# Fused mixer and experts stage: the down matmuls of an expert in two halves, in two slots

**Profiler page.** One profiled execution on the slowest core, in us unless ns is written; L12 is line 12 of the kernel. 1 busy time (PEld: TensorE's weight loads), 2 busy tenths in 40 slices (PEclk: granted clock), 3 DMA queues, 4 the chain that ended last, 5 costly groups with the idle time before them and its releaser, 6 DMA issues. The chain is left out here.

```text
span 1303.2 us, 15265 instructions
## 1 busy us (share of the span) xinstructions
PE 1008.4 (77%) x4346; PEld 590.7 (45%) x4346; DVE 1006.2 (77%) x2454; ACT 586.6 (45%) x962; POOL 521.9 (40%) x433
## 2 busy tenths in 40 slices
PE   5588878878778788787686475538778689999996
PEld 4354534434444433443343211116656346666665
DVE  6433398898999989989988878855477878877863
ACT  0123456446546546465474354313315245555552
POOL 2001165564565655656646666531150123222200
PEclk9699888789888989989998665557958879999998
DMA  6000388777976987878879889932000000000000
GB/s 191 5 1 1 92 198 195 194 180 176 219 185 172 217 194 186 207 174 212 210 185 230 196 211 237 241 86 89 1 1 1 1 1 1 9 9 9 17 10 16
DMA packets 50767, 154.93 MB, mean 119 GB/s; under 512 B 10370, under 2 KB 12260, under 8 KB 50428
## 3 DMA queue, kind: packets, MB, share of 16 engines
q1 hardware_dynamic: 45904, 149.84, 47.7%
q10 hardware_dynamic: 4780, 4.13, 1.0%
HBM read 143.46 MB, written 10.49 MB: 118 GB/s over the span
## 5 line engine op out<-in xcount | busy, mean ns | idle before, releaser
L599 POOL TENSOR_TENSOR l1c_read<-l1c_state,l1c_c 128x512 f32<-128x512 f32 x256 | 329.8, 1290 | 300.6 <-DVE l1c_state L731 282.2
L731 DVE TENSOR_TENSOR_SCAN l1c_state<-l_dec_bank,l1c_inflow 128x512 f32<-128x512 f32 x256 | 311.2, 1216 | 18.6 <-ACT l_dec_bank L872 18.4
L872 ACT ACTIVATE l_dec_bank<-l1c_lanes,l1c_a_neg 128x510 f32<-128x510 f32 x256 | 175.8, 687 | 216.1 <-DMA l1c_lanes<-scratch 108.4
L1058 PE MATMUL l_h_bank<-l0f_xc,w_l0f_w 128*128 128x512 f32 x256 | 162.9, 722 | 51.1 <-ACT l0f_hidden L890 50.6
L724 DVE TENSOR_TENSOR l1c_inflow<-l1c_lanes,l_b_bank 128x512 f32<-128x512 f32 x256 | 173.0, 676 | 22.4 <-DMA l1c_lanes<-scratch 19.8
L1066 PEld LDWEIGHTS l_fy_bank<-w_l0f_w,l0f_hidden 128*128 128x128 f32 x1024 | 138.0, 212 | 37.2 <-issue 36.0
L1066 PE MATMUL l_fy_bank<-w_l0f_w,l0f_hidden 128*128 128x128 f32 x1024 | 141.6, 297 | 4.2 <-DVE xt L749 4.2
L749 DVE SCALAR_TENSOR_TENSOR xt<-l_fy_bank,l0f_combine,xt 128x128 f32<-128x128 f32 x256 | 75.8, 338 | 65.8 <-PE l_fy_bank L1066 64.1
L890 ACT ACTIVATE l0f_hidden<-l_h_bank,w_l0f_b 128x512 f32<-128x512 f32 x128 | 86.6, 677 | 63.2 <-PE l_h_bank L1058 63.2
L1792 DVE SCALAR_TENSOR_TENSOR xt<-l_y_bank,l3c_combine,xt 128x128 f32<-128x128 f32 x256 | 72.1, 345 | 48.0 <-PE l_y_bank L1968 47.3
L995 PE MATMUL l_y_bank<-l1c_read,l1c_fold 128*32 128x512 f32 x512 | 84.3, 736 | 27.1 <-POOL l1c_read L599 27.1
(11 more groups left out here) (257 smaller groups left out, 1679.4 us busy)
## 6 DMA issues: line engine op xcount, KB each, us to landing
l1c_lanes<-scratch SPq DMA_DIRECT2D x256, 512.0 KB, 6.6
scratch<-l1c_delta SPq DMA_DIRECT2D x16, 512.0 KB, 3.1
xt<-in_x SPq DMA_DIRECT2D x8, 256.0 KB, 5.9
w_l0f_w<-in_l0f_w ACTq DMA_DIRECT2D x2, 1024.0 KB
out<-xt SPq DMA_DIRECT2D x8, 256.0 KB, 2.1
w_l3c_w<-in_l3c_w SPq DMA_DIRECT2D x3, 512.0 KB, 5.4
w_l1f_fc<-in_l1f_fc ACTq DMA_DIRECT2D x2, 256.0 KB, 3.0
w_l2c_fuse<-in_l2c_fuse SPq DMA_DIRECT2D x2, 256.0 KB, 2.9
```

The lines of the kernel that those rows point to most:

```text
L599: nc.gpsimd.tensor_tensor(read[:, u % READS, :], state[:, u % STATES, :], c_all[:, group(u) % 2, :], ALU.mult).then_inc(read_done, 1)
L731: nc.vector.tensor_tensor_scan(state[:, u % STATES, :], dec_bank[u % 2][:], inflow[:, u % DEEP, :], 0.0, ALU.mult, ALU.add).then_inc(state ...
L872: nc.scalar.activation(images(dec_bank[u % 2][:]), images(lanes[:, u % RING, 0, :]), ACT.Exp, scale=a_neg[:, j:j + 1]).then_inc(decay_read ...
L1058: nc.tensor.matmul(h_bank[:], w["l0f_w1"][:, e, f * P:(f + 1) * P], fxc[:, k, :], start=True, stop=True).then_inc(h_ready, 1)
```

**Timings so far.**

| what | value |
|---|---|
| median of 3 runs | 1305.71 us (1299.51 to 1306.64) |
| profiled execution | 1305.01 us, span 1303.2 us |
| PE busy | 1008.4 us (77%), mean granted clock 0.849 |
| DVE busy | 1006.2 us (77%) |
| ACT busy | 586.6 us (45%) |
| POOL busy | 521.9 us (40%) |
| `fy_bank` matmuls (L1066) | 141.6 us busy, 1024 records |
| `xt` adds of experts (L749) | 75.8 us busy, 256 instructions |
| scans (L731) | 311.2 us busy, 256 instructions |

**Computes.**

```python
# feed-forward of block 0: E = 8 experts, top 2; D = 128, F = 256
weights = softmax over the two best of (layernorm(x) @ wg + bg)
y = sum over e of weights[..., e] * (relu(layernorm(x) @ w1[e] + b1[e]) @ w2[e] + b2[e])
x = x + y
# mixer of block 1, for each (d, s) state channel, along the 256 tokens of an image
h_t = exp(delta_t * A) * h_(t-1) + delta_t * u_t * B_t
y_t = sum over s of h_t * C_t
```

**Change tried.** The 8 down matmuls of an expert (four tiles, two matmuls each) no longer stand together in slot 4e + 5. Those of tiles 0 and 1 stand in slot 4e + 3 and those of tiles 2 and 3 in slot 4e + 5; each half raises `fy_ready` and waits for the adds of the half before it. VectorE adds the halves in slots 4e + 4 and 4e + 6, where it did so in 4e + 6 and 4e + 7; for the last expert slots 0 and 2 of the next step take the place of slot 2 alone.

```diff
--- before.py
+++ after.py
@@ -739,7 +739,7 @@
                     norm_f.normalise(ve, c, k, tile_of(core, c), lambda i: fxn[:, i, :], fxn_ready)
 
                 def add_experts(c, k, e, h):
-                    ve.wait_ge(fy_ready, E * c + e + 1)
+                    ve.wait_ge(fy_ready, 2 * E * c + 2 * e + h + 1)
                     if e == 0:
                         have(ve, "yb", c, 1)
                     else:
@@ -767,11 +767,10 @@
                             flow_in(c + 1, 0)
                         if u == 22 and has(c, 3):
                             router.route(ve, c + 3, 1 - k, logits, logits_ready, [0])
-                        if u == 2 and has(c, 1):
-                            add_experts(c + 1, 1 - k, E - 1, 0)
-                            add_experts(c + 1, 1 - k, E - 1, 1)
-                        if u >= 6 and u % 4 >= 2 and has(c, 2):
-                            add_experts(c + 2, k, u // 4 - 1, u % 4 - 2)
+                        if u in (0, 2) and has(c, 1):
+                            add_experts(c + 1, 1 - k, E - 1, u // 2)
+                        if u >= 4 and u % 2 == 0 and has(c, 2):
+                            add_experts(c + 2, k, u // 4 - 1, u % 4 // 2)
                         if u == 3 and has(c):
                             make_over(c, 1)
                         if u == 3 and has(c, 1):
@@ -1058,10 +1057,10 @@
                     nc.tensor.matmul(h_bank[:], w["l0f_w1"][:, e, f * P:(f + 1) * P], fxc[:, k, :], start=True, stop=True
                                      ).then_inc(h_ready, 1)
 
-                def down(c, e):
+                def down(c, e, h):
                     pe.wait_ge(hidden_ready, TILES * c + FT * e + FT)
-                    wait_reuse(pe, added, CT * (E * c + e))
-                    for i in range(CT):
+                    wait_reuse(pe, added, CT * (E * c + e) + 2 * h)
+                    for i in (2 * h, 2 * h + 1):
                         for f in range(FT):
                             mm = nc.tensor.matmul(fy_bank[:, i * P:(i + 1) * P], hidden[:, (FT * e + f) % 4, i * P:(i + 1) * P],
                                                   w["l0f_w2"][:, e, f, :], start=(f == 0), stop=(f == FT - 1))
@@ -1079,7 +1078,7 @@
                         if u == 0 and has(c):
                             project_dt(c, k, 1)
                         if u == 1 and has(c, 1):
-                            down(c + 1, E - 1)
+                            down(c + 1, E - 1, 1)
                         if u in (2, 8, 19) and has(c):
                             project_bc(c, k, {2: 1, 8: 2, 19: 3}[u], 0)
                         if u in (3, 9) and has(c):
@@ -1116,8 +1115,10 @@
                             up(c + 2, k, u // 2 + 1)
                         if u == 30 and has(c, 3):
                             up(c + 3, 1 - k, 0)
+                        if u % 4 == 3 and has(c, 2):
+                            down(c + 2, u // 4, 0)
                         if u % 4 == 1 and u > 1 and has(c, 2):
-                            down(c + 2, u // 4 - 1)
+                            down(c + 2, u // 4 - 1, 1)
 
                 loop_of_steps(pe, step)
```

**After the run.**

| | before | with the change |
|---|---|---|
| median | 1306.18 us (1299.51 to 1307.96, 4 runs) | 1289.55 us (1285.71 to 1294.90, 4 runs) |
| span of the profiled execution | 1303.2 us | 1289.7 us |
| start of the first scan | 161.6 us | 146.7 us |
| from the first scan to the end of the span | 1141.6 us | 1143.0 us |

A forecast was written before the change was run, and what follows sets the result against it. It took TensorE to set the pace in the two steps without a scan and VectorE to bound the scanning steps. Sum: 1305.7 - 7 - 3 = about 1296 us; predicted 1297 us, range 1286 to 1308.

The forecast's parts named there:

- The pause is filled: Steps -2 and -1: half the down matmuls, about 0.98 us, fills TensorE's 0.78 us relu wait; expert about 3.9 us, not 4.54.
- 12 experts x 0.6 = 7 us: Ahead of the first scan: eight experts of chunk 0 and four of chunk 1 save 0.6 us each, 7 us in all.
- 17 waits for the relu: TensorE's waits between two ups for the relu to empty the one up bank: seventeen, summing to 16.7 us.
- The wait of the second half under an up: Steps without a scan: the second half's new wait for VectorE's adds, some 0.6 us, lies under an up of 1.1 us.
- While scans run: Scanning steps: VectorE has one half left to add, not two, after its wait; 0.6 us per step, about 3 us in all.
- busy all the way up to slot 14: Scanning steps: TensorE works without a pause up to slot 14, so the second half ends where the whole did.
- The way to slower: Scanning steps: waits for adds delay scans through ScalarE's decays, about 2 us per step, giving about 1315 us; slower chance 0.10.

**Why the prediction was right in direction and too small in size.**

**The main cause.** The kernel got 16.6 us faster (1306.18 to 1289.55 us, ratio 0.9871) because TensorE, which sets the pace in the two steps before any scan, pauses less between the matmuls of the experts, and because with fewer pauses its clock stays up. The first scan starts 15.0 us earlier. With halves in these two steps alone the kernel took 1288.8 us, as with the full change; with halves in the scanning steps alone it took 1304.5 us beside 1304.7 us before.

**The pause is filled: right.** The prediction said that half of the down matmuls fills the 0.78 us in which the second up waits for the relu, and that an expert would take about 3.9 us instead of 4.54. It takes 3.84 us. That the matmuls must be halved was tested: with all eight together in the earlier slot an expert took 4.55 us, and the kernel 1304.9 us.

**The clock: in no term, and this is the step that failed.** The prediction gave the stretch ahead of the first scan 12 experts x 0.6 = 7 us, and it measured 15.0 us. The two timelines of TensorE split this. The stretch from the first up of chunk 0 to the first up of chunk 1 shrank from 44.05 to 37.50 us, that from there to the matmul of the time step in slot 18 from 33.44 to 29.12 us, and that from there to the first scan from 28.32 to 24.01 us; the first up itself was 0.2 us later. About 6.2 us of it are the granted clock and about 9.0 us the pauses:

- The clock, 6.2 us by the rows that ran long. In the kernel before, the granted clock was 0.79 from 100 to 108 us and 0.57 from 139 to 147 us, where it is 1.00 with the change; eight down matmuls took 3.58 us there instead of 2.03. These two falls cost 4.95 us. The other 1.3 us are an earlier rise at the first expert, and of such a rise part can be luck: kernels that are the same up to there differed by 1.3 us. With filler matmuls of no use in the pauses of the old kernel, which filled TensorE's idle time and kept the order of its useful work, the clock stayed at 1.00, the two stretches that had the falls took 1.65 and 2.97 us less, and the first scan came 5.1 us earlier. The Trainium skill, "TensorE: Matmul & The Clock Gate", Part 1, says that the gate follows how busy the array has been lately, and that the full rate has to be earned by activity; the run with the filler agrees.
- The pauses of the twelve experts that were counted gave about 7.9 us (6.55 + 4.32 less 1.67 and 1.27 of clock), against 7 forecast. This term was nearly right.
- The other experts of chunk 1 were left out of the count and gave about 1 us in pauses (4.31 less 3.28 of clock). The first scan does stand behind the adds of expert 6, so they were on the path, but a new wait of 2.00 us for VectorE's adds ate most of it. With the old form for the last four experts the kernel took 1293.3 us, and the intervals of the two ratios overlap (0.9884 to 0.9946, and 0.9821 to 0.9902 with all of chunk 1 in halves). Its first scan was 5.3 us later in the trace, of which 4.6 us were clock; of these, 1.4 us belong to a fall that came before the two kernels differ.

The signs stood in the trace of before: the two slow stretches, and among the 17 waits for the relu that the prediction took as alike one of 2.53 us, at whose end the clock was down.

**The wait of the second half under an up: right with one exception.** VectorE adds a half in about 0.6 us while an up of 1.0 us runs. Ahead of the first scan TensorE waited 0.15 us for an add at 85.3 us, and 2.00 us only at 134.8 us, where VectorE was busy with the router. The Trainium skill, "PSUM — Partial Sum Buffer", "PSUM bank collisions raise a hardware error", says to guard by bank and quadrant (32 partitions) and not by address. By that rule the wait cannot be dropped, as both halves use one bank on all 128 partitions. No run here takes the wait away.

**While scans run: 3 us forecast, none found.** The prediction let VectorE add the moved half while it would have waited anyway. Instead VectorE now waits at both adds, 1.18 us in slot 12 and 1.13 us in slot 14, for the one wait of 2.02 us. In this one stretch its waits did get shorter all the same, since those for the decays fell from 1.17 and 0.45 us to 0.23 us: 3.64 us together before, 2.54 us now. Over all the scanning steps they did not: the waits for down matmuls grew from 12.1 us in 6 places to 23.3 us in 21, and those for the decays shrank from 18.4 to 12.8 us, 30.5 us together before and 36.1 us now. So the forecast priced one slot and left out the waits that came up in others. TensorE was also not busy all the way up to slot 14, but only from 567.25 us on, after pauses of 3.99 and 0.78 us. From the first scan to the end of the span the kernel took 1143.0 us against 1141.6, and kernels with the old form in these steps took 1139.8 to 1146.3 us, so a difference of 3 us could not be seen in one profile; the run with halves only there (ratio 0.9988, 0.9963 to 1.0012) leaves room for 4.8 us.

**The way to slower: did not happen.** TensorE does wait for adds there, 41.6 us in 31 places, but the scans' wait for the decays, through which this was to reach VectorE, got shorter, and the stretch kept its length within 1.5 us.

Predicted were 1297 us within 1286 to 1308; the time was 1289.55 us. That it lies inside the range owes something to luck. The time is 7.5 us below the forecast, mostly for the clock, which was in no term of the sum, and the 3 us beside the scans, which were not found, brought the forecast nearer to it. What is not settled: how the clock's share shows in the total, since the median of the run with the filler moved by 2.8 us only (ratio 0.9983, 0.9953 to 1.0012), and how the 15 us split in other executions, since every split here is read from one profile of each kernel.

**What to carry to other kernels.**

Where an engine in order alternates between producers of one buffer (here ups into one bank) and has other work whose inputs are long ready, cut that work into as many pieces as there are pauses and put one into each; moving it as a block only moves the pause. Count the experts, tiles or chunks up to the instruction that opens the next stage, and look at the granted clock of the very stretch: where it is under 1.00 next to pauses, closing the pauses can give back the clock too, here about 6 us on top of 9. In the steps where VectorE set the pace, the same cut gave nothing that could be measured (ratio 0.9988).

**What the runs showed of the hardware.**

Filler matmuls of no use (128 x 128, about 0.24 us each), 13 in slots 18 and 19 of step -1 and three in each other slot 4e + 3 of steps -2 and -1, made the kernel's useful matmuls faster: at 139 us eight down matmuls took 2.03 us with them and 3.58 us without. A pause of 1.64 us with half an expert's down matmuls ahead of it kept the clock; a pause of 1.86 us with three fillers ahead of it and one of 2.53 us with neither lost it. With only twelve experts in halves the clock fell at 125.5 us after pauses of 1.21 and 0.87 us, and a stretch with the same instructions and the same pauses kept it in the kernel with the full change. So the place of a fall cannot be read from one pause, and it can differ between executions of the same instructions.
